# Summing expert outputs in the last stage of a fused Mamba and mixture-of-experts layer: where each load and each sum is done

## What was changed

The tile count becomes the largest number that 32,768 rows in 16 groups can need, 143. All middle x (16 x 256 KB) is read in the expert stage, one batch behind every eighth tile, into a buffer of its own. A partition now holds four neighbouring tokens, so a partition's part of a gather is 8 KB in one piece, and of a middle-x read or a store 2 KB. GpSimd adds two of the four rows, TensorE sums that and the other two (all four for the last batch). The normalisation goes from VectorE to ScalarE, as scale and shift; GpSimd computes the shift in two small operations. The loops over batches are written out.

```diff
-NT = TOKENS * TOPK // TILE + NE
+NT = (TOKENS * TOPK + NE * (TILE - 1)) // TILE
...
-            schedule(sp, tile)
+            for t in range(NT):
+                tile(t, t % RING)
+                if t % RING == RING - 1 and t // RING < NB:
+                    combine.load_xm(sp, t // RING)
             combine.sync(sp)
...
             schedule(pool, tile)
+            combine.gpsimd(pool)
...
-        self.xm = sb("xm", [P, SETS, JT, DM])
+        self.xm = sb("xm", [P, NB, JT, DM])
...
+    def load_xm(self, sp, c):
+        sp.dma_start(self.xm[:, c], self.x1_d[c].rearrange("(p j) c -> p j c", p=P)
+                     ).then_inc(self.xm_in, 16)
 
     def sync(self, sp):
+        for q, y_out in enumerate(self.scattered):
+            sp.wait_ge(y_out, 32 * len(range(q, NT, 4)))
+        for c in range(NB):
+            u = c % self.SETS
+            if c >= self.SETS:
+                sp.wait_ge(self.sum_ready, c - self.SETS + 1)
+            sp.dma_start(self.yk[:, u].rearrange("p j k c -> p (j k c)"),
+                         self.yk_d[c * L * TOPK:(c + 1) * L * TOPK, :].rearrange(
+                             "(p r) c -> p (r c)", p=P)).then_inc(self.yk_in[u], 16)
+
+    def gpsimd(self, pool):
+        nc = self.nc
+
+        def pair(c):
+            u = c % self.SETS
+            pool.wait_ge(self.yk_in[u], 16 * (c // self.SETS + 1))
+            nc.gpsimd.tensor_tensor(self.yk[:, u, :, 0], self.yk[:, u, :, 0], self.yk[:, u, :, 1],
+                                    ALU.add).then_inc(self.pair_ready, 1)
+
+        def shift(c):
+            q = c % 2
+            pool.wait_ge(self.r_ready, c + 1)
+            if c >= 2:
+                pool.wait_ge(self.n_ready, c - 1)
+            nc.gpsimd.tensor_tensor(self.mr[:, q], self.mv[:, q, :, 0], self.rr[:, q], ALU.mult
+                                    ).then_inc(self.mr_made, 1)
+            pool.wait_ge(self.mr_made, c + 1)
+            nc.gpsimd.tensor_scalar(self.mr[:, q], self.mr[:, q], -1.0, None, ALU.mult
+                                    ).then_inc(self.mr_ready, 1)
+
+        pair(0)
+        pair(1)
+        for c in range(NB):
+            shift(c)
+            if c + 2 < NB - 1:
+                pair(c + 2)
...
+        for c in range(NB):
+            u = c % self.SETS
+            alone = c == NB - 1
+            if alone:
+                pe.wait_ge(self.yk_in[u], 16 * (c // self.SETS + 1))
+            else:
+                pe.wait_ge(self.pair_ready, c + 1)
+            if c >= self.SETS:
+                pe.wait_ge(self.n_ready, c - self.SETS + 1)
             for k in range(TOPK):
+                if k != 1 or alone:
+                    last = nc.tensor.matmul(
+                        self.sums[u].rearrange("p (j c) -> p j c", j=JT), ident[:],
+                        self.yk[:, u, :, k, :], start=(k == 0), stop=(k == TOPK - 1))
             last.then_inc(self.sum_ready, 1)
...
+        def normal(c):
+            u, q = c % self.SETS, c % 2
+            act.wait_ge(self.mr_ready, c + 1)
+            if c >= 2:
+                act.wait_ge(self.res_ready, c - 1)
+            for j in range(JT):
+                last = nc.scalar.activation(
+                    self.nrm[:, q, j], self.sums[u][:, j * DM:(j + 1) * DM], ACT.Identity,
+                    scale=self.rr[:, q, j:j + 1], bias=self.mr[:, q, j:j + 1])
+            last.then_inc(self.n_ready, 1)
...
+        for c in range(NB):
+            scale_of(c)
+            normal(c)
+            if c:
+                store(c - 1)
+        store(NB - 1)
...
+        def finish(c):
+            q = c % 2
             dve.wait_ge(self.n_ready, c + 1)
+            if c == 0:
+                dve.wait_ge(self.xm_in, 16 * NB)
+            if c >= 2:
+                dve.wait_ge(self.stored[q], 16 * (c // 2))
+            dve.sem_inc(self.passed2, 1)
+            nc.vector.tensor_tensor(self.res[:, q], self.nrm[:, q], self.xm[:, c], ALU.add
                                     ).then_inc(self.res_ready, 1)
...
+        for c in range(NB):
+            total(c)
+            if c:
+                finish(c - 1)
+        finish(NB - 1)
```

More of the change, by code:

```diff
@@ L1646, in __init__ @@
         self.lnv, self.rr = sb("lnvc", [P, 2, JT]), sb("rrc", [P, 2, JT])
+        self.mr = sb("mrc", [P, 2, JT])
         self.yk_in = [sem(f"yk_in{q}") for q in range(SETS)]
-        self.xm_in = [sem(f"xm_in{q}") for q in range(SETS)]
+        self.xm_in = sem("xm_in")
         self.stored = [sem(f"cstored{q}") for q in range(2)]
[L1650 to L1669, removed]
-    def sync(self, sp):
[L1672 to L1692, removed]
@@ new lines, in __init__ @@
+        (self.pair_ready, self.sum_ready, self.st_ready, self.v_ready, self.l_ready, self.r_ready,
+         self.mr_made, self.mr_ready, self.n_ready, self.res_ready, self.passed2) = (
+            sem(n) for n in ("pair_ready", "sum_ready", "st_ready", "cv_ready", "cl_ready",
+                             "cr_ready", "cmr_made", "cmr_ready", "cn_ready", "res_ready",
+                             "passed2"))
+    def load_xm(self, sp, c):
+        sp.dma_start(self.xm[:, c], self.x1_d[c].rearrange("(p j) c -> p j c", p=P)
+                     ).then_inc(self.xm_in, 16)
@@ L1697, in tensor, with scale_of @@
             pe.wait_ge(done, count)
[L1699 to L1703, removed]
+        for c in range(NB):
[7 more added lines that the diff above has]
+                pe.wait_ge(self.n_ready, c - self.SETS + 1)
             for k in range(TOPK):
-                last = nc.tensor.matmul(
-                    self.sums[u].rearrange("p (j c) -> p j c", j=JT), ident[:],
-                    self.yk[:, u, :, k, :], start=(k == 0), stop=(k == TOPK - 1))
+                if k != 1 or alone:
+                    last = nc.tensor.matmul(
+                        self.sums[u].rearrange("p (j c) -> p j c", j=JT), ident[:],
+                        self.yk[:, u, :, k, :], start=(k == 0), stop=(k == TOPK - 1))
             last.then_inc(self.sum_ready, 1)
-        self.schedule(pe, step)
     def scalar(self, act):
         nc = self.nc
-        def step(c, u):
-            q = u % 2
+        def scale_of(c):
+            q = c % 2
             act.wait_ge(self.v_ready, c + 1)
@@ L1722, in step, with store @@
                                  ).then_inc(self.r_ready, 1)
+        def normal(c):
[8 more added lines that the diff above has]
+            last.then_inc(self.n_ready, 1)
+        def store(c):
+            q = c % 2
             act.wait_ge(self.res_ready, c + 1)
-            act.dma_start(self.out[bass.ds(c, 1)].rearrange("a (j p) c -> p (a j) c", p=P),
-                          self.res[:, q]).then_inc(self.stored[q], 16)
+            act.dma_start(self.out[c].rearrange("(p j) c -> p j c", p=P), self.res[:, q]
+                          ).then_inc(self.stored[q], 16)
         nc.scalar.preload_act_table_set("natural_log_exp_and_others")
-        self.schedule(act, step)
+        for c in range(NB):
[4 more added lines that the diff above has]
+        store(NB - 1)
         for q in range(2):
@@ L1733, in vector, with total @@
         nc = self.nc
-        def total(c, u):
-            q = u % 2
+        def total(c):
+            u, q = c % self.SETS, c % 2
             dve.wait_ge(self.sum_ready, c + 1)
+            if c >= 2:
+                dve.wait_ge(self.mr_ready, c - 1)
             dve.sem_inc(self.passed2, 1)
@@ L1747, in total @@
             last.then_inc(self.v_ready, 1)
[L1749 to L1756, removed]
-            dve.wait_ge(self.n_ready, c + 1)
[L1758 to L1762, removed]
-                                    ).then_inc(self.res_ready, 1)
[L1765 to L1771, removed]
+        def finish(c):
+            q = c % 2
+            dve.wait_ge(self.n_ready, c + 1)
+            if c == 0:
+                dve.wait_ge(self.xm_in, 16 * NB)
+            if c >= 2:
+                dve.wait_ge(self.stored[q], 16 * (c // 2))
+            dve.sem_inc(self.passed2, 1)
+            nc.vector.tensor_tensor(self.res[:, q], self.nrm[:, q], self.xm[:, c], ALU.add
+                                    ).then_inc(self.res_ready, 1)
+        for c in range(NB):
[3 more added lines that the diff above has]
+        finish(NB - 1)
 _INS = ['L0_attn_x', 'L0_attn_norm_w', 'L0_attn_norm_b', 'L0_attn_in_proj_w', 'L0_attn_conv_w',
```

## The computation

```python
x = x + _layernorm(mamba(_layernorm(x)))               # "middle x"
logits = h @ router_weight.T + router_bias             # h = _layernorm(x), 8192 tokens
top_v, top_i = jax.lax.top_k(logits, 4)
routing[token, top_i] = softmax(top_v)
out_e = down(glu(gate(h), up(h)))                      # every expert, H=128, I=256
out = jnp.einsum('eth,te->th', out_e, routing)         # sum over the 4 chosen experts
x = x + _layernorm(out)
```

## The kernel as it stood

| what | value |
|---|---|
| time, median of 3 runs (lowest to highest) | 1800.61 us (1799.57 to 1800.7) |
| the profiled execution: time, span | 1796.95 us, 1795.1 us |
| busy share of the span: TensorE, VectorE, ScalarE, GpSimd | 81%, 86%, 57%, 68% |
| share of the chain that ended last: L1601 + L1585 (both) in the expert stage | 8% + 5% + 5% |
| same chain: DMA of `yk<-expert_out` | 2% |
| one `bn_stats`, `bn_aggr`, normalisation (each 4 a batch) and add in the last stage | 285, 157, 397 and 692 ns |
| one logarithm and one exponential of ScalarE in the last stage | 297 and 205 ns |

### Its profile

The page is one execution under the profiler, slowest core; times in us unless marked ns, Lnnn a source line. Parts: engine busy times, 40 slices in busy tenths (PEclk is TensorE's granted clock), DMA queues, the critical chain, the costliest instruction groups (busy, mean ns, idle before and its releaser), DMA issues. The chain is left out here.

```text
span 1795.1 us, 27271 instructions
## 1 busy us (share of the span) xinstructions
PE 1447.6 (81%) x6976; PEld 830.4 (46%) x6976; DVE 1541.7 (86%) x2440; ACT 1015.6 (57%) x1864; POOL 1216.3 (68%) x1042
## 2 busy tenths in 40 slices
PE   3688888788878977878878787765099999999966
PEld 1333333333333333333433333322099999999922
DVE  3799999999999999999999999997377777777746
ACT  2765664755656656566475564643176666666611
POOL 2155587777877877778777787787667666767700
PEclk9698998898998999899899899898599999999989
DMA  6112132222322222222223231221433444444378
GB/s 71 54 71 88 58 105 78 87 104 75 105 81 101 84 87 94 86 96 86 96 80 110 75 105 69 88 90 51 139 105 117 117 116 118 119 118 119 105 265 274
DMA packets 139304, 183.51 MB, mean 102 GB/s; under 512 B 47683, under 2 KB 113999, under 8 KB 130966
## 3 DMA queue, kind: packets, MB, share of 16 engines
q1 hardware_dynamic: 108054, 133.75, 23.8%
q0 software_dynamic: 21504, 42.26, 7.0%
q10 hardware_dynamic: 9600, 5.79, 1.1%
HBM read 127.21 MB, written 56.60 MB: 102 GB/s over the span
## 5 line engine op out<-in xcount | busy, mean ns | idle before, releaser
L722 POOL TENSOR_TENSOR hc<-hs_wd,cs_bd 128x1024 f32<-128x1024 f32 x256 | 612.8, 2394 | 196.0 <-DVE hs_wd L893 181.4
L893 DVE TENSOR_TENSOR_SCAN hs_wd<-dA,pD 128x1024 f32<-128x1024 f32 x256 | 584.8, 2284 | 7.3
L1233 PE MATMUL pY<-hc,ident 128*128 128x512 f32 x1024 | 547.3, 656 | 4.2 <-POOL hc L722 3.4
L1456 POOL DMA_INDIRECT expert_out<-yo,xr x288 | 284.1, 987 | 131.9 <-issue 103.9
L882 DVE TENSOR_TENSOR pD<-du,pB 128x1024 f32<-128x1024 f32 x256 | 313.2, 1224 | 21.0 <-DVE hs_wd L893 2.3
L1233 PEld LDWEIGHTS pY<-hc,ident 128*128 128x128 f32 x1024 | 209.6, 209 | 201.5 <-issue 185.0
L566 ACT ACTIVATE dA<-delta,a_neg 128x512 f32<-128x512 f32 x256 | 182.9, 714 | 193.0 <-DVE hs_wd L893 100.4
L772 POOL DMA_INDIRECT expert_rows<-rows,slu x224 | 229.5, 1024 | 79.2 <-POOL rows L764 34.6
L1224 PE MATMUL pB<-bcs,sel 96*128 96x512 bf16 x256 | 106.2, 416 | 184.7 <-DVE pD L882 184.4
L1517 DVE TENSOR_SCALAR ut<-pU,bu 128x256 f32<-128x256 f32 x288 | 126.3, 479 | 112.9 <-PE pU L1585 112.2
L569 ACT ACTIVATE dA<-delta,a_neg 128x511 f32<-128x511 f32 x256 | 180.9, 706 | 0.0
(11 more groups left out here) (207 smaller groups left out, 1957.5 us busy)
## 6 DMA issues: line engine op xcount, KB each, us to landing
cs_bd<-c_rows SPq DMA_DIRECT2D x64, 1024.0 KB, 4.6
xr<-expert_rows SPq DMA_DIRECT2D x144, 194.0 KB
yk<-expert_out SPq DMA_DIRECT2D x16, 1024.0 KB, 8.2
expert_out<-yo,xr POOLq DMA_INDIRECT x288
xa<-in_L_attn_x_dram SPq DMA_DIRECT2D x16, 256.0 KB, 2.8
xb<-in_L_attn_x_dram SPq DMA_DIRECT2D x16, 256.0 KB, 3.2
x_mid<-x1s SPq DMA_DIRECT2D x16, 256.0 KB, 2.4
xm<-x_mid SPq DMA_DIRECT2D x16, 256.0 KB, 5.7
```

What stands on the lines that cost most here:

```text
L722: nc.gpsimd.tensor_tensor(hc[:, n % RING].rearrange("p (h l) -> p h l", h=HALF), hs[:, n % RING].rearrange("p (h l) -> p h l", h=HALF), cs ...
L893: nc.vector.tensor_tensor_scan(hs[:, n % RING], dA[:, n % RING], pD[:], 0.0, ALU.mult, ALU.add).then_inc(S["h_done"], 1)
L1233: last = mm(pY[:, h * L:(h + 1) * L], ident[:], hc[:, n % RING, h * L:(h + 1) * L], start=(n == 0), stop=(n == NS - 1))
L1456: nc.gpsimd.indirect_dma_start(yk_d, bass.IndirectOffsetOnAxis(ap=ids[:, u, sx, ID:ID + 1], axis=0), yo[:, u % 4, sx, :], None, bounds_che ...
```

## On the chip

The edit hardly moved the run time (-0.45%).

The changed kernel takes 1792.8 us (median of 6 runs, 1790.59 to 1793.76) where the kernel before takes 1799.57 us beside it. The ratio on record is 0.9955, interval 0.9942 to 0.9967: faster by 0.45%, which is about 8 us; the two medians shown differ by 6.8 us. The profiled execution has a span of 1789.9 us (before: 1795.1).

A forecast was written before the change was run, and what follows sets the result against it. The prediction took the DMA engines and a new loop through GpSimd to bound the last stage. Tile 2.8, batches 11 and end 1.5 made about 15 us off 1800.6: 1785.5 us, range 1779 to 1792.

The forecast's parts named there:

- the tile: Expert stage, paced by TensorE at 2.76 us a tile: leaving out the 144th removes about 2.8 us.
- the step between batches: Last stage: 3.5 to 3.6 us a batch, from about 4.3, gaining about 11 us in fifteen periods.
- the end: Behind the last gather, 13.5 us before: loses DVE's queueing, gains the shift, about 1.5 us shorter.
- the DMA rate: Last stage, first bound: 1.31 MB a batch without middle x, 3.4 us at 385 GB/s, 3.9 at 337.
- the loop through GpSimd: Last stage, second bound: pair sum of batch c+2 follows batch c's shift; about 7 us for two, 3.5 each.
- the early read of middle x: Middle-x reads move into the expert stage, hidden behind TensorE; a last-stage batch then moves 1.31 MB.
- The way to a slower kernel: Last stage: GpSimd's loop near 10 us for two batches, 5 us each, ending near 1808 us; slower 0.03.

## Afterwards

### Why the prediction was right in direction and too large

**Direction and total.** The forecast was 15 us off 1800.6, to 1785.5 us (1779 to 1792). Measured were 1792.8 us and a ratio of 0.9955, about 8 us (interval 6 to 10). Faster, as forecast, but about half as much, and the median lies 0.8 us above the range. The sum had the tile, the step between batches and the end; the step between batches was too large.

**The main cause of the outcome.** The last stage of the changed kernel is paced, in its middle, by waits for stores to land, not by bytes and not by one engine. Before, a gather was issued only behind a middle-x read that waited for an older result; that loop took 16.4 to 17.2 us for four batches, 4.1 to 4.3 each. The change broke it, and ran into the next one at nearly the same place: with two result buffers an add waits for the store of two batches earlier, 8.0 us for two batches by the chain. With four result buffers and nothing else changed those waits fell from 14.6 us to none, two batches took 6.87 us in five turns of six, and the kernel took 1787.4 us, a ratio of 0.992 (0.99 to 0.9941) in place of 0.9955 (0.9942 to 0.9967): 13 to 14 us off, near the 15 that were forecast. That is why the gain was half. In the kernel before, taking away the queue's wait alone gave 0.9997: by the chain the store wait, 8.0 to 8.8 us for two batches, took over at once.

More buffers are not the only way out. With the pair sum put ahead of the shift and still two result buffers the kernel took 1786.6 us, a ratio of 0.9932 (0.9911 to 0.9954): its adds waited 13.2 us for stores, but its sums started earlier and caught up in the end. So the store wait seems to have cost what it did together with GpSimd's order, in which the next pair sum stands behind a shift that needs VectorE's statistics; both remedies at once were not run.

**The step that failed: "I take 3.5 to 3.6 us a batch, a gain of about 11 us".** The forecast knew two bounds, the DMA rate and the loop through GpSimd (shift, pair sum, six passes, statistics, scale). The second was sized well: 3.44 us a batch while nothing else held, against 3.5 forecast, and 3.46 over batches 2 to 14 with four result buffers. What was missing is the store wait, a line of the diff (the add waits for `stored` of two batches earlier) that was not priced; the kernel before has it too, but there the adds waited only 0.2 us for stores. The time of a batch before was read too long as well: 4.3 us came from dividing 69.3 us by sixteen, with the wait for the first gather in it, where the starts of the sums give 63.3 us for fifteen steps, 4.22 each; with that the same step gives about 10 us in place of 11. Measured, batches 2 to 14 took 3.78 us each (4.18 before), 4.9 us gained; batch 2 began its sums 15.9 us after the first gather in place of 14.9, which took 1.0 back; and the step from batch 14 to 15 gave 1.5. That is 5.4 of the 11 us.

**The DMA engines as the first bound.** The forecast read a share of 0.99 at 337 GB/s as full engines and let the early read of middle x make room. In the changed kernel they were busy, but not the limit. With middle x read in the last stage again (3.1 MB more) the changed kernel took the same time: ratio 0.9954 against 0.9955, a last stage of 76.2 against 76.5 us, at 379 GB/s in place of 317. So the early read as such, argued as the source of the gain, brought nothing measurable. Larger pieces alone, in the kernel before, gave 0.9992 (0.9981 to 1.0003), and its loop of gather and middle-x read stayed, 16.3 and 16.9 us a turn. Whether the smaller pieces would have filled the DMA engines once that loop is gone is not shown.

**The split of sums.** With the split undone and the rest kept, the ratio was 0.9942 (0.9921 to 0.9963), no worse than with it, at a last stage 1.5 us longer. So the split brought nothing measurable here. That it pays once the store wait or the order on GpSimd is out of the way is argued, not shown: four result buffers without the split were not run.

**The start of the stage.** It was not in the sum, and it took 1.0 us back. In the changed kernel TensorE had waited 13.4 us for the first pair sum; its granted clock was 0.50 of full speed between 1714 and 1722, the lower of its two levels, 1.2 GHz, and the first six passes took 5.47 us where later ones took 2.86. The pair sum of batch 2 stood behind the shift of batch 0, which needed those passes.

**The end.** Forecast 1.5 us shorter from the start of the last sums to the end; measured 12.6 us in place of 13.5, 0.9 shorter.

**One tile fewer, 2.8 us.** Likely, not shown. A tile still takes 2.76 us. The expert stage of the two profiled executions differs by only 0.7 us (415.5 and 414.8), but all five executions with 143 tiles (412.6 to 414.8, mean 413.8) were shorter than all three with 144 (415.5 to 419.4, mean 417.6); one execution of each kernel, and a spread as large as the term. The middle-x reads did hide there, as forecast: 412.9 us without them, 412.6 to 414.8 with them.

**The way to a slower kernel** (a pair sum of 2.4 us, tiny GpSimd operations of 1 us, 1808 us) did not come: the pair sum took 1.26 us, the two operations of the shift 0.20 and 0.22.

What stays open: how the 8 us divide between the tile, the queue's wait and the larger pieces. Neither the split nor the early read, each undone alone, lost the gain, and neither the larger pieces nor the lifted wait, each alone in the kernel before, gave it.

### What to carry to other kernels

Draw the loops of a pipelined stage before summing its work: for each buffer, from the wait that frees it through everything until it is free again, divided by the number of buffers. Here a ring of two results whose turn includes a store to HBM took 8.0 us for two batches while stores took up to 8.5 us to land, though no compute engine was full. What such a wait costs depends on what stands behind it in program order: more buffers helped, and so did issuing the work that does not need the result first. And do not read a DMA share near one as a limit by itself: at a share of 0.89 the stage read 3.1 MB more in the same time, and the share became 0.98. Reading more in the same time is the test.

### What the runs showed of the hardware

- A store of 256 KB landed in 2.0 us at the end of the changed kernel, when nothing else moved. The median of its sixteen stores is 5.8 us, and the slowest, issued at 1766.54 while gathers were still landing, took 8.5. The Trainium skill, in "DMA: Bandwidth & Descriptors", section "Queues, rings and completion order", says that each DMA engine goes round between the queues it has work for, one packet of descriptors at a time. The trace fits that in so far as stores on ScalarE's queue were up to four times slower while gathers on SyncE's were under way; the turns themselves it does not show.
- VectorE's add took 692 ns in the kernel before and with the split undone, but 871 ns by the mean in the changed kernel. One began at 1753.31, while GpSimd's pair sum ran from 1753.18 to 1754.44, and ended at 1754.99, some 0.55 us after it; two others, of 1.53 and 1.44 us, are part of the loop of 8.0 us. The Trainium skill, in "SBUF — State Buffer", section "SBUF: two separate sides", says that a VectorE operation with two inputs in SBUF and a GpSimd operation that reads SBUF share a port pair which the first to start holds for its whole instruction. The trace agrees: the add finished roughly one add's length after the pair sum.
- The share of DMA time was 0.98 at 379 GB/s in the changed kernel with the late reads, and 0.99 at 340 in the 50 us from 1723 in the kernel before with its smaller pieces: the same share, another rate.
